# A selective scan on eight cores: the products with B for three state groups of four as diagonal matmuls, the sums over states in 64x64 tiles

## The edit

- From the second stretch on, three pairs of states of every four ("turned" steps) no longer use GpSimd for the product with B. TensorE transposes dt*u once for each stretch and channel tile, four tiles of 112 pixels; ScalarE copies it to SBUF (DUT). The product is then 8 matmuls a step: DUT (112x128) as weights, a diagonal 112x112 matrix of B as the moving data, into the PSUM tile; a ninth one puts the carried state in its column. ScalarE writes the exponentials of these steps to the SBUF slot instead. The diagonals are made by ScalarE copies into the zeroed tile EB, stored to DRAM once for each forward stretch, and read back in place of the rows of B.
- GpSimd multiplies by C in all turned steps, VectorE in all plain ones after the first stretch (as before in the first).
- The steps of a stretch are ordered so that one plain step is followed by three turned ones of the same channel tile.
- The sum over states of the first two channel tiles is four 64x64 matmuls a step, that of the third two matmuls with 128 rows and 64 columns; y then lies in three tiles in place of two, and the two waves of matmuls behind the scan that read it have three terms in place of two. TensorE sums five steps later than it used to. There are eight slots and six row buffers (six and four before).

```diff
-        N_BB, N_ROWS = 6, 4
+        N_BB, N_ROWS = 8, 6
+        PERIOD = 4
+        NLB = SW // TT
+        NQS = (PERIOD - 1) * GN
+        NDG = NGN // PERIOD * NQS
+        WDG = NDG * TT
         xd_mm = sem("xd_mm")
...
-                Y_BANKS, A_BANK, XD_BANK = (0, 0, 1), 2, 6
+                ORDER = [(g, k) for g0 in range(0, NGN, PERIOD) for k in range(KS) for g in range(g0, g0 + PERIOD)]
+
+                Y_OF, A_BANK, TILE_BANK = ((0, 0), (0, 0), (2, 1)), 3, 7
+                Y_SLICE = ((0, 2), (2, 3))
                 DELTA_BANK = [7, 1, 0] + (TILES - 3) * [7]
-                POOL_LAG = 3
-                PROJECT_PE, KEEP_ACT = 2, 4
-                DELTA = {"pe": 5, "act": 7, "dve": 7, "pool": 12}
-                Y_LATE = 2
+                TURN_B_BANK = [2] + (NSC - 1) * [7]
+                POOL_LAG, SUM_LAG, SAVE_LAG = 4, 5, 3
+                PROJECT_PE, KEEP_ACT, TURN_B_PE, KEEP_B_ACT = 1, 3, 4, 5
+                DIAG_ACT = (8, 11, 14, 16)
+                DELTA_PE, SOFT_ACT, DELTA_DVE, DU_POOL = (6, 9, 14), (7, 10, 15), (7, 10, 15), (11, 14, 19)
+                TURN_PE, KEEP_T_ACT = (12, 17, 20), (13, 18, 21)
+                Y_ADD = (3, 6)
+                PLAIN_C_POOL = ()
 
                 def at(n):
                     z, st = divmod(n, STEPS)
-                    return z, st // KS, st % KS
+                    return (z,) + ORDER[st]
+
+                def by_pe(n):
+
+                    z, g, k = at(n)
+                    return z > 0 and g % PERIOD > 0
 
                 def on_pool(n):
-                    return n % 16 in C_POOL
-
-                def on_pool_up_to(n):
-                    return sum(on_pool(i) for i in range(n + 1))
-
-                POOLED = [on_pool_up_to(n) for n in range(ALL)]
+                    return by_pe(n) or (n % 16 in C_POOL if n < STEPS else at(n)[2] in PLAIN_C_POOL)
...
+                def wait_tile(eng, n):
+
+                    if n < 2:
+                        return
+                    if on_pool(n - 2):
+                        eng.wait_ge(scanned, n - 1)
+                    else:
+                        wait_c(eng, n - 2)
+                        if is_saved(n - 2):
+                            eng.wait_ge(saved, SAVED[n - 2])
...
+                OFF = 512 - (SW + 1) - 1
+
                 def a_tile(n):
-                    b0 = A_BANK + 2 * (n % 2)
-                    return PS[:, b0:b0 + 2, :].rearrange("p b f -> p (b f)")[:, 0:GN * (SW + 1)]
+                    return flat_banks(n)[:, OFF:OFF + GN * (SW + 1)]
 
...
+                        if z > 0 and g % PERIOD > 0:
+                            sp.dma_start(BR[0:TT, slot, :].rearrange("p (j f) -> p j f", j=NLB), diagonals_of(g, c))\
+                                .then_inc(b_rows[slot], 16)
+                        else:
+                            sp.dma_start(BR[:, slot, :].rearrange("p (g n) -> p g n", g=GN), rows_of(g, c, 0))\
+                                .then_inc(b_rows[slot], 16)
+                        if old is not None:
...
+                    def turn_du(q):
+                        z, k = divmod(q, KS)
+                        pe.wait_ge(du_up, q + 1)
+                        pe.wait_ge(delta_up, KS * z + min(k + 2, KS))
+                        at_least(pe, dut_kept, KS * (z - 1) + k)
+                        for j in range(NLB):
+                            ins = pe.transpose(PS[0:TT, TILE_BANK, 128 * j:128 * j + 128],
+                                               DU[:, KS * (z % 2) + k, TT * j:TT * j + TT], w("ident"))
+                        ins.then_inc(dut_mm, 1)
+
+                    def times_b(n):
+                        z, g, k = at(n)
+                        slot = wait_rows(pe, b_rows, n)
+                        pe.wait_ge(dut_kept, KS * (z - 1) + k + 1)
+                        wait_tile(pe, n)
+                        b0 = A_BANK + 2 * (n % 2)
+                        for s in range(GN):
+                            for j in range(NLB):
+                                at_p = (0 if s else OFF + 1) + TT * j
+                                pe.matmul(PS[0:128, b0 + s, at_p:at_p + TT], DUT[:, KS * (z % 2) + k, j, :],
+                                          BR[0:TT, slot, GN * TT * j + TT * s:GN * TT * j + TT * s + TT], start=True, stop=True)
+                        if n % SWEEP >= STEPS:
+                            pe.wait_ge(saved, SAVED[n - STEPS])
+                        pe.matmul(PS[0:128, b0, OFF:512:SW + 1], w("ident"), hc[:, column(n):column(n) + GN],
+                                  start=True, stop=True).then_inc(bq_up, 1)
+
+                    def sum_states(n):
+                        z, g, k = at(n)
+                        st, y = n % STEPS, k // 2
+                        if st == FIRST_SUM[y]:
+                            at_least(pe, y_kept, 2 * (z - 1) + y + 1)
+                            if z == 0 and y == 1:
+                                pe.wait_ge(bt_kept, 1)
+                        wait_c(pe, n)
+                        first, last = st == FIRST_SUM[y], st == LAST_SUM[y]
+                        for s in range(GN):
+                            out = slice(64 * s, 64 * s + 64)
+                            if y:
+                                ins = pe.matmul(PS[out, 2, 0:SW], w("fold"), slot_of(n)[:, s, 1:], start=first, stop=last)
+                            else:
+                                for r in range(2):
+                                    ch = slice(64 * r, 64 * r + 64)
+                                    ins = pe.matmul(PS[out, r, 0:SW], w("ident")[ch, ch], slot_of(n)[ch, s, 1:],
+                                                    start=first, stop=last)
+                        ins.then_inc(summed, 1)
...
+                            for q in due(TURN_PE, n):
+                                turn_du(q)
+                            if by_pe(n):
+                                times_b(n)
+                        if n >= SUM_LAG:
+                            sum_states(n - SUM_LAG)
...
+                    def diagonal(z, j):
+                        c, done = (z + 1) % NSC, NLB * z + j
+                        act.wait_ge(bt_kept, c + 1)
+                        if done == 0:
+                            act.wait_ge(diag_zero, 1)
+                        at_least(act, diag_stored, 16 * done)
+                        nc.scalar.activation(EB[:, 0:WDG].rearrange("p (o i t) -> p o i t", i=NQS, t=TT)[:, :, :, 0],
+                                             diag_columns(BT[:, min(c, 1), j, :]), ACT.Copy).then_inc(diag_up, 1)
+                        act.wait_ge(diag_up, done + 1)
+                        act.dma_start(dg_dram[c, j, :].rearrange("(p f) -> p f", f=WDG + 1), EB[:, :]).then_inc(diag_stored, 16)
+
+                    def keep_du(q):
+                        act.wait_ge(dut_mm, q - KS + 1)
+                        if q >= 3 * KS:
+                            act.wait_ge(bq_up, TURNED[step_of(q // KS - 2, NGN - 1, q % KS)])
+                        nc.scalar.activation(DUT[:, q % (2 * KS), :, :], PS[0:TT, TILE_BANK, 0:NLB * 128]
+                                             .rearrange("p (j d) -> p j d", d=128), ACT.Copy).then_inc(dut_kept, 1)
...
+                    def decays(n):
+                        z, g, k = at(n)
+                        act.wait_ge(delta_up, KS * z + k + 1)
+                        if by_pe(n):
+                            at_least(act, summed, n - N_BB + 1)
+                            a = slot_of(n)
+                        else:
+                            wait_tile(act, n)
+                            a = segments(a_tile(n))
+                        for j in range(GN):
+                            ins = nc.scalar.activation(a[:, j, :], DL[:, KS * (z % 2) + k, :], ACT.Exp,
+                                                       scale=Aneg[:, column(n) + j:column(n) + j + 1])
+                        ins.then_inc(a_up, 1)
...
+                            if not by_pe(n):
+                                times_b(n)
...
                     def scan_step(n):
                         dve.wait_ge(a_up, n + 1)
-                        dve.wait_ge(b_up, n + 1)
-                        dve.wait_ge(carried, n + 1)
-                        a, b = a_tile(n), Bb[n % N_BB][:, :, :].rearrange("p g n -> p (g n)")
-                        dve.tensor_tensor_scan(b if on_pool(n) else a, a, b, 0.0, ALU.mult, ALU.add).then_inc(scanned, 1)
+                        slot, tile = slot_of(n)[:, :, :].rearrange("p g n -> p (g n)"), a_tile(n)
+                        if by_pe(n):
+                            dve.wait_ge(bq_up, TURNED[n])
+                            a, b = slot, tile
+                        else:
+                            dve.wait_ge(b_up, n + 1 - TURNED[n])
+                            dve.wait_ge(carried, n + 1 - TURNED[n])
+                            a, b = tile, slot
```

(115 more changed lines are left out.)

167 lines of the change are left out of this document (106 added, 61 removed).

## What the kernel has to compute

```python
def _selective_scan(u, delta, A, Bm, Cm, Dv):     # u: L x 768 channels, 16 states
    def step(h, inps):
        u_t, dt, B_t, C_t = inps
        dA = jnp.exp(dt[:, :, None] * A)
        h = dA * h + (dt * u_t)[:, :, None] * B_t[:, None, :]
        y = jnp.einsum('bdn,bn->bd', h, C_t) + Dv * u_t
        return (h, y)
...
flat = xc.reshape(b, d, L)                        # d = 192, L = 56*56 pixels
flipped = xc[:, :, ::-1, ::-1].reshape(b, d, L)
xl = jnp.swapaxes(jnp.concatenate([flat, flat, flipped, flipped], axis=1), 1, 2)
A = -jnp.exp(A_log)
x_dbl = xl @ W_x
...
delta = jax.nn.softplus(dt_r @ W_delta + b_delta)
y = _selective_scan(xl, delta, A, Bm, Cm, Dp)
...
yh = jnp.transpose(y1 + y2 + y3 + y4, (0, 2, 3, 1))
```

## Where the time went without the edit

| | before |
|---|---|
| time, median of 3 | 1599.43 us (1579.85 to 1629.09) |
| time of the profiled execution | 1582.89 us |
| its span, slowest core | 1581.1 us |
| PE busy | 1233.3 us, 78% |
| DVE busy | 1306.9 us, 83% |
| ACT busy | 856.4 us, 54% |
| POOL busy | 1033.4 us, 65% |

### One profiled run, no edit

One profiled execution on the slowest core, in us unless ns is written; L12 is line 12 of the kernel. 1 busy time (PEld: TensorE's weight loads), 2 busy tenths in 40 slices (PEclk: granted clock), 3 DMA queues, 4 the chain that ended last, 5 costly groups with the idle time before them and its releaser, 6 DMA issues. The chain is left out here.

```text
span 1581.1 us, 17223 instructions; the slowest of 8 cores (1565.8 to 1581.1 us)
## 1 busy us (share of the span) xinstructions
PE 1233.3 (78%) x4960; PEld 557.9 (35%) x4960; DVE 1306.9 (83%) x1488; ACT 856.4 (54%) x2284; POOL 1033.4 (65%) x700
## 2 busy tenths in 40 slices
PE   6999999879577776777767676767767676799887
PEld 3466544334132333333223232323222232233442
DVE  7477576528789999999999999999999999936557
ACT  0677555553555555646555464655556464445556
POOL 4022343020599999999999999999999999800000
PEclk9999999899789898998998989888989988899888
DMA  6210000000555444344544435464565566210001
GB/s 169 64 23 2 1 2 2 1 31 21 95 130 117 105 106 116 96 111 100 115 107 105 116 95 108 101 116 105 104 105 106 101 108 118 35 31 1 1 0 31
DMA packets 63501, 118.74 MB, mean 75 GB/s; under 512 B 4010, under 2 KB 61674, under 8 KB 62782
## 3 DMA queue, kind: packets, MB, share of 16 engines
q1 hardware_dynamic: 63406, 117.63, 35.2%
HBM read 110.66 MB, written 2.81 MB: 72 GB/s over the span
## 5 line engine op out<-in xcount | busy, mean ns | idle before, releaser
L1062 PE MATMUL PS<-Bb,WP 128*128 128x448 f32 x1344 | 642.3, 629 | 279.6 <-POOL Bb L1150 231.9
L1141 POOL TENSOR_TENSOR Bb<-DU,BR 128x896 f32<-128x896 f32 x336 | 693.9, 2094 | 2.1 <-DMA BR<-bc_rows 2.0
L1062 PEld LDWEIGHTS PS<-Bb,WP 128*128 128x128 f32 x1344 | 277.5, 217 | 641.8 <-POOL Bb L1150 282.8
L1187 DVE TENSOR_TENSOR_SCAN PS<-PS,Bb 128x898 f32<-128x898 f32 x231 | 466.5, 2019 | 3.4 <-ACT PS L1114 3.4
L1114 ACT ACTIVATE PS<-DL,Aneg 128x449 f32<-128x449 f32 x672 | 399.3, 625 | 0.0
L1193 DVE TENSOR_TENSOR Bb<-PS,CR 128x896 f32<-128x896 f32 x231 | 251.5, 1089 | 19.7 <-DVE PS L1187 0.9
L1150 POOL TENSOR_TENSOR Bb<-Bb,CR 128x896 f32<-128x896 f32 x105 | 202.7, 1930 | 41.5 <-ACT hc L1090 30.1
L1187 DVE TENSOR_TENSOR_SCAN Bb<-PS,Bb 128x898 f32<-128x898 f32 x105 | 211.8, 2017 | 0.0
L1090 ACT ACTIVATE hc<-PS 128x2 f32<-128x2 f32 x198 | 33.8, 171 | 296.5 <-DVE Bb L1193 296.2
L1096 ACT ACTIVATE Bb<-hc 128x2 f32<-128x2 f32 x336 | 67.0, 199 | 65.8 <-DVE Bb L1193 57.8
L1129 POOL TENSOR_TENSOR DU<-DL,U 128x448 f32<-128x448 f32 x42 | 43.8, 1043 | 58.7 <-DVE DL L1174 58.7
(11 more groups left out here) (276 smaller groups left out, 1747.1 us busy)
## 6 DMA issues: line engine op xcount, KB each, us to landing
BR<-bc_rows SPq DMA_DIRECT2D x112, 448.0 KB, 6.7
CR<-bc_rows SPq DMA_DIRECT2D x112, 448.0 KB, 4.7
VR_turned<-Vp SPq DMA_DIRECT2D x6, 544.5 KB, 9.0
M<-in_masks_dram SPq DMA_DIRECT2D x1, 1715.0 KB, 17.5
WP<-in_packed_dram SPq DMA_DIRECT2D x1, 1562.0 KB, 17.1
VR_turned<-in_x_dram SPq DMA_DIRECT2D x1, 1176.0 KB, 10.5
xg_save<-XG SPq DMA_DIRECT2D x1, 1176.0 KB, 5.6
XG_again<-xg_save SPq DMA_DIRECT2D x1, 1176.0 KB, 8.5
```

Of the source, the lines that this page charges most:

```text
L1062: ins = pe.matmul(PS[0:128, Y_BANKS[k], 0:SW], w("ident"), Bb[n % N_BB][:, j, 1:], start=(first and j == 0), stop=(g == NGN - 1 and j == G ...
L1141: pool.tensor_tensor(Bb[n % N_BB][:, :, 1:], DU[:, slot:slot + 1, :].broadcast_to([128, GN, SW]), BR[:, j % N_ROWS, :, :], ALU.mult).then_ ...
L1187: dve.tensor_tensor_scan(b if on_pool(n) else a, a, b, 0.0, ALU.mult, ALU.add).then_inc(scanned, 1)
```

## A guess before measuring

TensorE was to become the limit or close to it, four steps taking 10.7 us against VectorE's 11.4: 55 us saved, about 10 lost behind the scan, from 1599 to about 1550 us; predicted 1540, between 1465 and 1610, 8 times in 10.

## On the chip

The edit cost 4.0% of the run time.

The changed kernel takes 1645.39 us (median of 4, 1635.15 to 1658.81) against 1589.64 us, a ratio of 1.0405 with a 95% interval of 1.0294 to 1.0517. It is slower; a gain had been forecast. In some executions the cores of one die run slower than the others, whatever the kernel, and the ratio leaves those out.

The account below looks back on a forecast made before the run.

Parts of the forecast that it names:

- what the pieces cost: TensorE in the scan: about 2.0 us a turned product with carried state, about 0.9 us a sum over states.
- the price of a record: Sum over states on TensorE: small tiles overlap at 0.11 us a record, so eight records take about 0.9 us.
- TensorE's own need in four steps: Scan: 9.6 us for products and sums, about 10.4 us with transposes, deltas and projections.
- the step from TensorE's need to the pace: Scan: two PSUM tiles prevent full overlap, so 10.4 us of TensorE becomes about 10.7 us for four steps.
- The likeliest time: Whole kernel: put at 1540 us rather than about 1550, as the fills may run closer to 1.8 us.
- that TensorE would keep its full clock: TensorE, with fewer pauses, should keep its full clock; the granted clock before was 0.90.
- the third term of the two waves of matmuls behind the scan: Behind the scan: a third term in the two waves costs about 10 us.
- The way to a slower kernel that had been named: Scan: half overlap or TensorE drains make a sum 1.5 us, four steps 12.8, about 1715 us; slower by over 2%: 0.19.

Follow-up runs that it names:

- the extra zeros: The kernel before with four more matmuls of 64 columns in each step, which add zeros to y: 1629.58 us, 1.0191 of before.

## Review

### Why the prediction was wrong

In the changed kernel three of every four steps are turned: their product with B is made by TensorE. The prediction said that TensorE would become the limit or close to it and put four steps (one plain, three turned) at 10.7 us, where they had taken 11.4, and so 55 us less time in the scan, at full clock. The measured outcome is 1645 us, 4% slower.

**The main cause: with three products of four on TensorE, TensorE is the limit. A stretch of 24 steps takes at full clock almost what it took before, and each us at half clock, which had cost nothing, now adds 0.45 us.** TensorE was busy 377.5 us of 400 and VectorE waited 66.2 us for it. At full clock the 13 stretches after the first would take 891 us (67.9 us each backwards, 67.5 to 70.1 forwards) against 899 before; on the eight cores, with 38 to 75 us at half clock, they took 910 to 926. With half of the product's matmuls left out the time fell to 1502 us, with two groups of four turned to 1574 (ratio to before 0.9885), with none turned, and all the rest of the change kept, it was 1611, which can't be told from before by the slowest core. By the middle core of the eight, which scatters less, it is 1573 us before, 1589 with none turned, 1555 with two of four and 1617 with three. So the turned products cost 28 us where two of four had gained 34, and the rest of the change costs 16.

**Right in size: what the pieces cost.** The turned product with the carried state was put at 2.0 us and measured 2.10; the sum in small tiles at 0.9, measured 0.91. For the sum there was luck in it, as the price of a record had been read from 32x32 tiles and then used for 64x64 ones. TensorE's own need in four steps had been put at 10.4 us; it comes to 3 x 3.01 + 0.91 = 9.94 us, and with three transposes of 0.58 and three matmuls of 0.9 for the deltas in a stretch of six fours, 10.7 us. The small tiles do overlap: four 64x64 matmuls took 0.91 us where two whole ones take 1.59. By the Trainium skill's page "TensorEngine Tiling (Array Packing)", Tiling Modes, a 64x64 division gives four independent tiles; the trace agrees.

**Wrong: the step from TensorE's need to the pace.** The prediction allowed 0.3 us in four steps for what the engines don't overlap. It was 0.6 backwards (67.9 / 6 = 11.3 us) and more in four of the forward stretches, where the projections of B and C also fall on TensorE (70.1 / 6 = 11.7 us). They had been counted as if spread thin. Against 69.2 / 6 = 11.5 us before, the saving at full clock was 8 us and not 55. The likeliest time had even been lowered because products "may run closer to 1.8 us"; they did, 1.87, but the carried state comes on top. A gain of 0.7 us in 11.4 left no room for such errors: the whole forecast rested on the difference of two nearly equal numbers.

**Wrong: that TensorE would keep its full clock.** It had fewer pauses, but between 500 and 1250 us the granted clock rose only from 0.89 to 0.91 before to 0.96 to 0.97, and its meaning changed. Before, the eight cores spent 171 to 188 us of the 13 stretches at half clock (1.2 GHz) and took 896 to 901 us; with none turned it was 556 to 603 us at half clock and still 891 to 901 us. VectorE was the limit in both (busy 386 and 391 us of 400). In the changed kernel it is 38 to 75 us, and the cores with more of it take longer: core 1 with 38 us 910, core 2 with 75 us 926, and a straight line through the eight gives 0.45 us for each us at half clock. At the middle core that makes some 27 us, which turn a saving of 8 into a loss of 20 (918 against 898). By the Trainium skill's "TensorE: Matmul & The Clock Gate", Part 1, half rate is the default and activity of the engine releases it; the traces agree in the main: with TensorE busy 233 us of 400 the granted clock was 0.69 (none turned), with 282 us 0.90 (before), with 378 us 0.98 (changed), with 392 us 1.00 (sums by whole matmuls); but 330 us had 0.94 (two groups turned) and 349 us 0.90 (half of the product), so busy time alone doesn't set it.

**Left out: the first stretch.** It is not turned but shares the new order and the transposes. On core 0 it took 80.3 us against 72.1 (start of the first scan to start of the 25th): GpSimd there waited 13.2 us for rows of B from the DMA. Over the eight cores it was 69 to 82 us against 69 to 74, 72 against 71 at the middle core, so core 0 is one of the three that lost here. With none turned the middle core took 79. The two rows are core 0 of the changed kernel and of before over that stretch (PE, PEld, DVE, ACT, POOL, clock):

```profile
412.00:494.00 82.00, 43.19 (x187) 13.22 (x186) 68.31 (x45) 45.85 (x120) 66.31 (x35) 0.71 0.64 147
```
```profile
417.00:489.00 72.00, 52.93 (x106) 21.61 (x106) 66.42 (x44) 39.20 (x105) 70.52 (x38) 0.84 0.67 133
```

**Right: the work behind the scan.** 10 us had been put on the third term of the two waves of matmuls behind the scan; from the last addition to y to the end core 0 takes 201.5 us against 192.6.

On core 0 these make the sum: 5 us earlier at the scan, 8 in the first stretch, 23 in the others, 9 behind: 35 us, the difference of its spans (1616.3 and 1581.1). The 23 are 922 against 899 us, with 61 us at half clock, where full clock would give 891.

**What adds to the slowest core.** The profiled spans differ by 66 us, not 35, as core 4 came to the scan at 452.0 us, before at 414.2. In the attention stage, whose code is the same, it spent 72 us in one piece at half clock, with TensorE busy 94.5 us of 100. Core 4 after and before, 150 to 250 us:

```profile
150.00:250.00 100.00, 94.51 (x874) 48.56 (x880) 49.67 (x158) 44.29 (x184) 25.90 (x66) 0.66 0.01 2
```
```profile
150.00:250.00 100.00, 95.24 (x1229) 49.19 (x1242) 69.01 (x213) 56.20 (x251) 35.80 (x91) 1.00 0.01 2
```

Three cores of eight had such a spell, one of eight in each of four other variants, none with the extra zeros or in the profile of before; but other executions of the kernel before have single cores of 1587 to 1597 us with a granted clock of 0.89 to 0.90 where their neighbours have about 1570 us and 0.91. Three of eight is one profiled execution. The spell doesn't follow TensorE's load in the scan (with the sums by whole matmuls, TensorE at 392 us of 400, one core had it; with the extra zeros, at about 364, none). Whether the change makes it more frequent stays open.

The way to a slower kernel that had been named, 64x64 matmuls that overlap only by half and 1715 us, did not happen. The costs of the pieces were right in size; the pace and the clock were not.

### What to carry to other kernels

When work is moved from a limiting engine to another one, compare the receiver's new total, with every small job it has (projections, transposes, carried states) and the clock it is granted, with the old pace; in this case a need of 10.7 against a pace of 11.5 us left no gain once pauses and clock were added, and moving less was better. Here one product fewer of four on TensorE turned 4% slower into 1% faster. And spells at half clock that cost nothing while TensorE had much slack (282 us busy of 400) cost nearly half their length once it was the limit; with two of four turned, at 330 us busy, they still cost.

### What the runs showed of the hardware

- Four 64x64 f32 matmuls of 448 columns take 0.91 us, two 128x128 ones 1.59 us; but the product of whole tiles next to them takes 2.10 us with its carried state in place of 1.93, so the net gain is 0.51 us a step.
- Sixteen f32 records of 112 columns, each with its own load of 128 columns of weights, take 1.87 us, 0.12 each. A whole sum takes 1.59 us for four records of 448 columns; at that rate 112 columns would take 0.10 us, an estimate, so little of a load shows.
- Less work on TensorE may mean slower work: with the rest of the change kept and no group turned, so with small tiles for the sums, the granted clock in the scan fell from 0.90 to 0.69, where TensorE was busy 233 us of 400. It cost nothing there, as VectorE was the limit (68 to 69 us a backward stretch).
- What half clock costs depends on who is the limit: 0.45 us per us over the eight cores with three of four turned, nothing to be seen before (171 to 188 us of it in 13 stretches) or with none turned (556 to 603).
- On the kernel before, 0.85 us of added work in a step on TensorE, which had 118 us of 400 to spare, cost 1.9% (1.45% to 2.36%) by the slowest core, part of which was a clock of 0.81 behind the scan on two cores. In the scan a core lost some 30 us, and VectorE waited longer for TensorE's sums and deltas.
